# Second attention by row tile: statistics, power, norm, turn, keys and queries one tile at a time

## What was changed

Tile 1's statistics read the output bank with no wait for the copy, and the copies of both tiles to `x` wait until the statistics have been read. Each tile has its own average, epsilon and power (128x1 each), and the norm is one instruction with both operations. Tile 0 is turned as soon as it is normed, then come the two mask matmuls, two fillers and tile 1's turn. Keys are projected in two blocks of 128 columns in banks of their own, and queries are taken in the order 0, 1. The first similarity matmuls now wait for both queries and for key block 0, the next for key block 1. The fillers around the turns are placed anew; the number ahead of the softmax stays 5.

```diff
@@ gpsimd
-            norm_rstd(2)
+            pool.wait_ge(s_b_ve0, 1)
+            nc.gpsimd.tensor_tensor(rstd[:, 0:1], ve[:, 0:1], neghalf[:, 0:1], ALU.pow).then_inc(s_b_rstd0, 1)
+            pool.wait_ge(s_ve, 2)
+            nc.gpsimd.tensor_tensor(rstd[:, 1:2], ve[:, 1:2], neghalf[:, 0:1], ALU.pow).then_inc(s_rstd, 1)
@@ vector
             nc.vector.bn_stats(stats[:, 0, :], y_banks[1][0]).then_inc(s_bn, 1)
+            dve.wait_ge(s_bn, 2 * TILES + 1)
+            nc.vector.bn_aggr(mv[:, 0, :], stats[:, 0, :]).then_inc(s_b_mv, 1)
+            dve.wait_ge(s_b_mv, 1)
+            ts(ve[:, 0:1], mv[:, 0, 1:2], LN_EPS, None, ALU.add).then_inc(s_b_ve0, 1)
             dve.wait_ge(s_y_psum[1], 2)
-            dve.wait_ge(s_x[1], 2)
             nc.vector.bn_stats(stats[:, 1, :], y_banks[1][1]).then_inc(s_bn, 1)
-            norm_moments(2)
-            norm_centre(2)
-            norm_apply(2)
+            dve.wait_ge(s_bn, 2 * TILES + 2)
+            nc.vector.bn_aggr(mv[:, 1, :], stats[:, 1, :]).then_inc(s_mv, 1)
+            dve.wait_ge(s_mv, 3)
+            ts(ve[:, 1:2], mv[:, 1, 1:2], LN_EPS, None, ALU.add).then_inc(s_ve, 1)
+
+            def b_normed(t):
+                dve.wait_ge(s_b_rstd0, 1) if t == 0 else dve.wait_ge(s_rstd, 2)
+                dve.wait_ge(s_x[t], 2)
+                ts(normed[:, t], x[:, t], mv[:, t, 0:1], rstd[:, t:t + 1], ALU.subtract, ALU.mult).then_inc(s_normed[t], 1)
+
+            def b_key(t):
+                dve.wait_ge(s_b_k_psum, t + 1)
+                ts(kTb[:, t * P:(t + 1) * P], b_keys[t], hd("bk"), -CAUSAL_SCALE, ALU.add, ALU.mult).then_inc(s_b_kT, 1)
+
+            b_normed(0)
+            b_normed(1)
             dve.wait_ge(s_b_tT_psum, 2)
-            nc.vector.tensor_copy(tT[:, P:], ring[3][:, 0:P]).then_inc(s_b_tT_dve, 1)
-            dve.wait_ge(s_b_k_psum, 1)
-
-            ts(kTb[:], ring[1][:, 0:SEQ], hd("bk"), -CAUSAL_SCALE, ALU.add, ALU.mult).then_inc(s_b_kT, 1)
+            nc.vector.tensor_copy(tT[:, P:], b_rows[1]).then_inc(s_b_tT_dve, 1)
+            b_key(0)
+            b_key(1)
@@ scalar
-            take_second(1)
-            act.wait_ge(s_bn, 2 * TILES + 1)
-            nc.scalar.copy(x[:, 0], y_banks[1][0]).then_inc(s_x[0], 1)
+            for t in range(TILES):
+                act.wait_ge(s_y_psum[t], 2)
+                act.wait_ge(s_bn, 2 * TILES + t + 1)
+                nc.scalar.copy(x[:, t], y_banks[1][t]).then_inc(s_x[t], 1)
             act.wait_ge(s_b_tT_psum, 1)
-            nc.scalar.copy(tT[:, 0:P], yb[:, 0:P]).then_inc(s_b_tT_act, 1)
+            nc.scalar.copy(tT[:, 0:P], b_rows[0]).then_inc(s_b_tT_act, 1)
+            b_query(0)
+            b_query(1)
@@ tensor
             spin(SPINS_LATE)
-            for t in range(TILES):
-                pe.wait_ge(s_normed[t], 2)
-                nc.tensor.transpose((yb, ring[3])[t][:, 0:P], normed[:, t], ident).then_inc(s_b_tT_psum, 1)
-            spin(SPINS_HOP)
-            pe.wait_ge(s_b_tT_act, 1)
-            pe.wait_ge(s_b_tT_dve, 1)
-            mm(ring[1][:, 0:SEQ], lt("wkb"), tT[:]).then_inc(s_b_k_psum, 1)
-            for t in LONG_FIRST:
-                mm(b_queries[t], lt("wqb"), tT[:, t * P:(t + 1) * P]).then_inc(s_b_q_psum, 1)
+            b_turn(0)
+            pe.wait_ge(s_x[1], 2)
             mm(yb[:, P:SEQ], hf("identb"), hf("maskb"), True, False)
             mm(ring[3][:, 0:P], hf("identb"), hf("maskb"), True, False)
-            pe.wait_ge(s_b_qT, 1)
+            spin(SPINS_TILE)
+            b_turn(1)
+            pe.wait_ge(s_b_tT_act, 1)
+            b_project_key(0)
+            b_project_query(0)
+            pe.wait_ge(s_b_tT_dve, 1)
+            b_project_query(1)
+            b_project_key(1)
+            pe.wait_ge(s_b_qT, 2)
             pe.wait_ge(s_b_kT, 1)
             mm(yb[:, 0:P], qTb[:, P:], kTb[:, 0:P], False, False)
+            pe.wait_ge(s_b_kT, 2)
             mm(yb[:, P:SEQ], qTb[:, P:], kTb[:, P:], False, True).then_inc(s_b_sim, 1)
-            pe.wait_ge(s_b_qT, TILES)
             mm(ring[3][:, 0:P], qTb[:, 0:P], kTb[:, 0:P], False, True).then_inc(s_b_sim, 1)
```

More of the change, by code:

```diff
@@ L70 @@
 SUMMED_BY_ACT = 1
-LONG_FIRST = (1, 0)
-SPINS_START, SPINS_COPY, SPINS_QUERIES, SPINS_X, SPINS_HOP, SPINS_NORM, SPINS_EXP = 17, 6, 4, 3, 3, 3, 5
-SPINS_SIMS, SPINS_LATE, SPINS_MEANS, SPINS_GATES, SPINS_DOWN = 14, 14, 4, 3, 4
+LAST_ORDER = (1, 0)
+SPINS_START, SPINS_COPY, SPINS_QUERIES, SPINS_X, SPINS_HOP, SPINS_NORM = 17, 6, 4, 3, 3, 3
+SPINS_SIMS, SPINS_LATE, SPINS_TILE, SPINS_SIM, SPINS_MEANS, SPINS_GATES, SPINS_DOWN = 14, 14, 2, 5, 4, 3, 4
 UNITS = [1, 2, 5, 3, 4, 6]
@@ L117, in hybrid_layer @@
         s_tT_psum, s_tT = sem("tT_psum"), sem("tT")
-        s_b_tT_psum, s_b_tT_act, s_b_tT_dve = sem("b_tT_psum"), sem("b_tT_act"), sem("b_tT_dve")
+        s_b_mv, s_b_ve0, s_b_rstd0, s_b_tT_psum, s_b_tT_act, s_b_tT_dve = [
+            sem("b_" + n) for n in ("mv", "ve0", "rstd0", "tT_psum", "tT_act", "tT_dve")]
         s_ebias, s_gate_sums_psum, s_gate_sums, s_xT_psum, s_xT, s_centred, s_score = [
@@ L251, in hybrid_layer @@
         ends_out = yb[0:HEADS * ENDS, 0:VW]
+        b_rows = [ring[0][:, 0:P], two[:, 0, 0:P]]
+        b_queries = [tr[:, 0:P], ring[0][:, 0:P]]
+        b_keys = [ring[1][:, 0:P], two[:, 1, 0:P]]
         b_sims = [ring[3][:, 0:P], yb[:, 0:SEQ]]
-        b_queries = [tr[:, 0:P], ring[0][:, 0:P]]
         job_banks = ring + [tr]
@@ L284, in _ @@
                     sp.dma_start(wdn4[to, r], wdn[rows, chunks, :]).then_inc(s_l_down_weights, 16)
-            sp.wait_ge(s_x[LONG_FIRST[0]], 4)
-            sp.dma_start(out[P:SEQ, :], x[:, LONG_FIRST[0]]).then_inc(s_stored, 16)
+            first = LAST_ORDER[0]
+            sp.wait_ge(s_x[first], 4)
+            sp.dma_start(out[first * P:(first + 1) * P, :], x[:, first]).then_inc(s_stored, 16)
             sp.wait_ge(s_stored, TILES * 16)
@@ L385, in _ @@
             experts(0)
-            norm_rstd(2)
+            pool.wait_ge(s_b_ve0, 1)
+            nc.gpsimd.tensor_tensor(rstd[:, 0:1], ve[:, 0:1], neghalf[:, 0:1], ALU.pow).then_inc(s_b_rstd0, 1)
+            pool.wait_ge(s_ve, 2)
+            nc.gpsimd.tensor_tensor(rstd[:, 1:2], ve[:, 1:2], neghalf[:, 0:1], ALU.pow).then_inc(s_rstd, 1)
             norm_rstd(3)
-            last_experts(LONG_FIRST)
+            last_experts(LAST_ORDER)
         @block.vector
@@ L650, in _ @@
             nc.vector.bn_stats(stats[:, 0, :], y_banks[1][0]).then_inc(s_bn, 1)
+            dve.wait_ge(s_bn, 2 * TILES + 1)
+            nc.vector.bn_aggr(mv[:, 0, :], stats[:, 0, :]).then_inc(s_b_mv, 1)
+            dve.wait_ge(s_b_mv, 1)
+            ts(ve[:, 0:1], mv[:, 0, 1:2], LN_EPS, None, ALU.add).then_inc(s_b_ve0, 1)
             dve.wait_ge(s_y_psum[1], 2)
-            dve.wait_ge(s_x[1], 2)
             nc.vector.bn_stats(stats[:, 1, :], y_banks[1][1]).then_inc(s_bn, 1)
-            norm_moments(2)
-            norm_centre(2)
-            norm_apply(2)
+            dve.wait_ge(s_bn, 2 * TILES + 2)
[11 more added lines that the diff above has]
+            b_normed(1)
             dve.wait_ge(s_b_tT_psum, 2)
-            nc.vector.tensor_copy(tT[:, P:], ring[3][:, 0:P]).then_inc(s_b_tT_dve, 1)
-            dve.wait_ge(s_b_k_psum, 1)
-            ts(kTb[:], ring[1][:, 0:SEQ], hd("bk"), -CAUSAL_SCALE, ALU.add, ALU.mult).then_inc(s_b_kT, 1)
-            for i, t in enumerate(LONG_FIRST):
+            nc.vector.tensor_copy(tT[:, P:], b_rows[1]).then_inc(s_b_tT_dve, 1)
+            b_key(0)
+            b_key(1)
+            for i, t in enumerate(LAST_ORDER):
                 dve.wait_ge(s_b_sim, i + 1)
@@ L750, in last_experts @@
                 gated(5)
-                close(LONG_FIRST[0])
-            last_experts(LONG_FIRST)
+                close(order[0])
+            last_experts(LAST_ORDER)
         @block.scalar
@@ L839, in _, with b_query @@
             experts(0)
-            take_second(1)
-            act.wait_ge(s_bn, 2 * TILES + 1)
-            nc.scalar.copy(x[:, 0], y_banks[1][0]).then_inc(s_x[0], 1)
-            act.wait_ge(s_b_tT_psum, 1)
-            nc.scalar.copy(tT[:, 0:P], yb[:, 0:P]).then_inc(s_b_tT_act, 1)
[L847 to L850, removed]
+            for t in range(TILES):
+                act.wait_ge(s_y_psum[t], 2)
+                act.wait_ge(s_bn, 2 * TILES + t + 1)
+                nc.scalar.copy(x[:, t], y_banks[1][t]).then_inc(s_x[t], 1)
+            def b_query(t):
+                act.wait_ge(s_b_q_psum, t + 1)
+                activate(qTb[:, t * P:(t + 1) * P], b_queries[t], ACT.Identity, bias=hd("bq")).then_inc(s_b_qT, 1)
+            act.wait_ge(s_b_tT_psum, 1)
+            nc.scalar.copy(tT[:, 0:P], b_rows[0]).then_inc(s_b_tT_act, 1)
+            b_query(0)
+            b_query(1)
+            for i, t in enumerate(LAST_ORDER):
                 act.wait_ge(s_b_min, i + 1)
@@ L898, in last_experts @@
                 activate(hs[:, 5], hl[:, 5], ACT.Square).then_inc(s_l_sq_act, 1)
[L899 to L903, removed]
```

(32 more changed lines are left out.)

## The program it belongs to

```python
x = x + attn_a(layernorm(x))      # 16 heads of 64, one shared key and value head, null keys
x = x + ffn(layernorm(x))         # 8 experts, top 2, and a shared expert
x = x + attn_b(layernorm(x))      # the second attention: one head of 128, causal
x = x + ffn(layernorm(x))

def attn_b(x, Wq, bq, Wk, bk, Wv, bv):
    Q = x @ Wq.T + bq
    K = x @ Wk.T + bk
    V = x @ Wv.T + bv
    s = where(causal, Q @ K.T / sqrt(128), -inf)
    return softmax(s) @ V
```

## The kernel as it stood

| | us |
|---|---|
| time before, median of 3 runs (70.81 to 71.39) | 71.23 |
| the profiled execution's own time | 71.54 |
| span of its slowest core (all cores 67.9 to 69.5) | 69.5 |
| granted clock, every core | 1.0 (full speed) |
| PE busy | 61.8 (89%) |
| DVE busy | 44.1 (63%) |
| ACT busy | 33.1 (48%) |
| POOL busy | 25.8 (37%) |

### Its profile

How to read it: one execution, slowest core, us unless ns; L and a number is a source line. 1 busy time by engine, 2 the same in 40 slices (tenths; PEclk the granted TensorE clock), 3 DMA queues, 4 the chain that set the end, 5 groups by cost and what they waited for, 6 DMA issues and landing times.

```text
span 69.5 us, 1636 instructions; the slowest of 8 cores (67.9 to 69.5 us)
## 1 busy us (share of the span) xinstructions
PE 61.8 (89%) x602; PEld 50.3 (72%) x602; DVE 44.1 (63%) x148; ACT 33.1 (48%) x86; POOL 25.8 (37%) x58
## 2 busy tenths in 40 slices
PE   3989999779879979999999989999958999999950
PEld 2648998478658967897899857778936967777830
DVE  0073178799489499419653686999554439799820
ACT  2502117971945979930000234396202454699820
POOL 5600019999893804997000077300040001560000
DMA  0849770000079900101101111000000000000002
GB/s 0 166 84 332 221 269 31 0 0 5 9 123 157 199 12 19 28 19 28 37 10 28 28 25 32 0 0 9 0 0 0 0 0 0 0 0 0 9 0 76
DMA packets 3944, 3.40 MB, mean 49 GB/s; under 512 B 2272, under 2 KB 3424, under 8 KB 3936
## 3 DMA queue, kind: packets, MB, share of 16 engines
q1 hardware_dynamic: 3504, 2.38, 13.0%
q0 software_dynamic: 144, 0.85, 6.9%
q10 hardware_dynamic: 288, 0.07, 0.4%
HBM read 3.62 MB, written 0.13 MB: 54 GB/s over the span
## 4 chain that ended last, share of the span: by engine, by line
PE 73%; ACT 6%; DVE 6%; issue 5%; DMA 4%; POOL 2%; DVEq 0%; ACTq 0%
PE ring L908 27%; PE two L908 17%; PE yb L908 10%; PE tr L908 5%; DMA x_sb<-in_x 4%; PE tr L1025 3%; PE ring L1146 3%; ACT qsq L771 3%; PE ring L1055 2%; POOL rstd L307 1%; ACT p L792 1%; PE ring L1281 1%; POOL p L332 1%; DVE kn L477 1%; PE ring L1245 1%
## 5 line engine op out<-in xcount | busy, mean ns | idle before, releaser
L908 PE MATMUL ring<-idle 128*128 128x256 bf16 x59 | 9.6, 322 | 1.1 <-DVE idle L423 1.1
L307 POOL TENSOR_TENSOR rstd<-ve,neghalf 128x2 f32<-128x2 f32 x3 | 2.1, 705 | 21.7 <-DVE ve L408 21.7
L321 POOL TENSOR_TENSOR rn<-ss,neghalf 128x8 f32<-128x8 f32 x4 | 6.6, 1647 | 7.3 <-DVE ss L493 7.3
L908 PEld LDWEIGHTS ring<-idle 128*128 128x128 bf16 x59 | 6.7, 116 | 2.7 <-DVE idle L423 1.1
L908 PE MATMUL two<-vals,p 128*64 128x65 f32 x192 | 6.9, 225 | 0.2 <-POOL p L332 0.2
L792 ACT ACTIVATE p<-ring,shift 128x508 f32<-128x508 f32 x8 | 5.1, 684 | 3.7 <-PE ring L908 3.7
L908 PEld LDWEIGHTS two<-vals,p 128*64 128x64 f32 x192 | 6.1, 137 | 0.9 <-issue 0.6
L908 PE MATMUL ring<-q,k_hi 128*128 128x508 f32 (+3 forms) x14 | 5.2, 380 | 1.0 <-issue 1.0
L332 POOL TENSOR_SCALAR_AFFINE_SELECT p<-p 128x128 f32<-128x128 f32 (+1 forms) x16 | 4.3, 294 | 4.3 <-ACT p L792 4.1
L908 PE MATMUL ring<-q,k_lo 128*128 128x508 f32 (+3 forms) x14 | 4.9, 371 | 0.0
L819 ACT COPY x_sb<-ring 128x128 f32<-128x128 f32 x1 | 0.3, 267 | 8.8 <-PE ring L908 8.8
(11 more groups left out here) (253 smaller groups left out, 161.5 us busy)
## 6 DMA issues: line engine op xcount, KB each, us to landing
half<-in_half POOLq DMA_DIRECT2D x1, 832.0 KB, 8.5
wout<-in_wout SPq DMA_DIRECT2D x1, 512.0 KB, 6.3
late<-in_late SPq DMA_DIRECT2D x1, 396.0 KB, 7.7
wdn<-half SPq DMA_DIRECT2D x24, 16.0 KB, 1.8
wq<-in_wq SPq DMA_DIRECT2D x2, 128.0 KB, 4.1
wq<-in_wq SPq DMA_DIRECT2D x1, 256.0 KB, 4.2
kvw<-in_kvw SPq DMA_DIRECT2D x1, 129.5 KB, 4.0
x_sb<-in_x SPq DMA_DIRECT2D x1, 128.0 KB, 3.0
```

Source lines behind the costliest of these rows:

```text
L307: nc.gpsimd.tensor_tensor(rstd[:], ve[:], neghalf[:, 0:TILES], ALU.pow).then_inc(s_rstd, 1)
L321: nc.gpsimd.tensor_tensor(rn[:, g].rearrange("p t h -> p (t h)"), ss[:, g, 1].rearrange("p t h -> p (t h)"), neghalf[:], ALU.pow).then_inc ...
L908: return nc.tensor.matmul(out_, lhsT, rhs, start=start, stop=stop, skip_group_check=True)
```

## Measured

Change in run time: -1.2%.

The changed kernel takes 70.35 us (median of 4 runs, 70.30 to 70.54), the kernel before 71.31 us (4 runs, 70.81 to 71.52): ratio 0.9875, 95% interval 0.9842 to 0.9908, or 0.9 us faster (0.66 to 1.13). The profiled execution took 70.35 us with a span of 68.6 us on its slowest core, 69.5 before. The granted clock lies at 0.994 or above on every core.

The account below looks back on a forecast made before the run. One serial chain across the engines, from the last expert matmul to the similarities, was taken to bound the kernel; 0.2 us from tile 1's earlier turn and 0.5 from the projections made 0.7 us less: 70.6 us, range 70.15 to 71.25.

Parts of the forecast that it names:

- The sum: From the last expert matmul to the similarities: 0.2 + 0.5 = 0.7 us less, or 0.55 us with a dearer single-column power.
- what follows: Work behind the first similarity matmul: the same work, which should shift rigidly.
- The projections: Key and query projections: query 1 starts 0.2 us earlier and takes 0.39 us; together with its start worth 0.5 us.
- Tile 1's turn: Transpose of tile 1 behind its norm: at about 51.58, 0.2 us earlier than before.
- The fused norm: Norm behind tile 1's power: lets tile 1 turn 0.2 us earlier, because tile 0 is out of its way.
- The single column's power: Power of one tile on GpSimd: estimated at 550 ns, with tile 1's done at 51.24, as before.
- The account of the statistics: VectorE ahead of the powers: tile 0's average and epsilon first, tile 1 behind; tile 1's epsilon done at 50.61.
- key 0 and query 0 run beneath tile 1's copy: TensorE projections: tile 0's key and query run during tile 1's copy, so query 1 goes first once that has landed.
- The way to the other side: Powers and hand-offs queue on GpSimd and VectorE; tile 1 comes 0.3 us later: 71.5 us; slower by over 1%: chance 0.08.

Follow-up runs that it names:

- the first experiments: Four runs that each undo one part of the change or do one part alone, timed on one chip against the kernel before, 71.38 us there.

## Afterwards

### Why the prediction was right

**The sum.** Forecast were 70.6 us and 0.7 us less; measured 70.35 us against 71.31, ratio 0.9875 (0.9842 to 0.9908). From the end of the last expert matmul to the first similarity matmul the kernel took 4.64 to 4.66 us before and takes 3.97 to 3.98 now, on every core: 0.67 us, and what follows, 15.5 to 15.6 us, moved rigidly as forecast. That stretch is the main cause of the gain: it is shorter because keys and queries are projected tile by tile, tile 1's statistics no longer wait for a copy, and tile 0 is turned well ahead of tile 1. About 0.24 us more lies between the core's span and the device time, a term that the forecast did not have and whose cause is open (see the last section).

| kernel | tile 0 turned | tile 1 turned | stretch |
|---|---|---|---|
| before | 2.30 | 2.49 | 4.65 |
| statistics from the bank alone | 2.01 | 2.21 | 4.36 |
| projections by tile alone | 2.30 | 2.49 | 4.41 |
| both | 2.01 | 2.21 | 4.13 |
| after | 1.71 | 2.31 | 3.97 |
| after, joint projections | 1.71 | 2.31 | 4.46 |
| after, one power | 2.35 | 2.84 | 4.46 |
| the same, turns close together | 2.35 | 2.61 | 4.46 |

(us after the end of the last expert matmul; "turned" is the start of the transpose.)

**The projections (forecast 0.5 us) were right as a whole.** Query 1 no longer stands behind a 256-column key matmul. With the projections put back alone the stretch grew from 3.97 to 4.46: 0.49 us. Query 1 started 3.02 us after the last expert matmul (forecast 3.06). Its row in the trace, though, is 0.49 us long, and the forecast had taken 0.39 from query 0's. Query 0's weights load while the matmul ahead of it runs (51.71, its matmul at 51.82). Query 1 waits for its copy, its weight load and its matmul start together (52.12), and its row is 0.49 us long, as key 0's is in the kernels with projections by tile alone (0.48) and with one power (0.49), where the two start together as well. So the forecast of 0.2 us from the earlier start and 0.5 us from the shorter matmul came out as 0.27 (3.29 to 3.02) and 0.40 us (0.89 to 0.49), and the sum held.

**Tile 1's turn (forecast 0.2 us earlier) came 0.18 us earlier, in part by luck.** Forecast was a turn 2.28 us after the last expert matmul, measured 2.31, from two errors that nearly cancel: the second power ended at 1.87 us instead of 1.94 (1.92 for the joint one before), and from there to the turn it took 0.44 us instead of 0.34. Of the 0.18 us, 0.05 is the earlier end of the power and 0.13 the path behind it, 0.57 us before, when tile 1's norm stood behind tile 0's; that much is as forecast. The fused norm itself shortens nothing: from the power's end to tile 0's turn it is 0.44 us with it and 0.38 before, since the subtraction used to run during the power. The single column's power took 0.57 us where 0.55 had been estimated.

The account of the statistics was incomplete. The forecast gave no gain to reading tile 1's statistics from the output bank, since its own schedule put tile 0's average and epsilon between the two statistics. With only the statistics taken from the bank, the stretch fell by 0.28 us and tile 1 was turned at 2.21, earlier than in the full change. The separate powers and their order on VectorE then gave 0.10 us of that back for tile 1.

**What the separate powers buy is tile 0's head start.** With all keys in one matmul the similarities start 2.15 us after tile 1's turn (2.49 + 2.15 = 4.64 before, 2.21 + 2.15 = 4.36 with the statistics from the bank alone, 2.31 + 2.15 = 4.46 in the changed kernel with that matmul put back). With projections by tile two paths compete. Tile 0's takes 2.11 us from its turn, through its copy, key 0, query 0 and the two query biases, which start 0.27 us apart on ScalarE (2.30 + 2.11 = 4.41, 2.01 + 2.11 = 4.12, and 2.35 + 2.11 = 4.46 in both kernels with one power). Tile 1's takes 1.66 us in the changed kernel (2.31 + 1.66 = 3.97), through its copy, query 1 and its bias. With tile 0 turned 0.19 to 0.49 us ahead, in four kernels, tile 0's path set the end; in the changed kernel, where it is 0.60 us ahead, tile 1's does. The difference of the two paths, 0.45 us, is an estimate of the head start that is needed, and a slightly low one: at 0.49 us it would give 2.84 + 1.66 = 4.50, and 4.46 was measured.

That is why projections by tile were worth 0.24 us alone, with 0.19 us of head start, and 0.49 in the changed kernel with 0.60: the forecast's "key 0 and query 0 run beneath tile 1's copy" rested on a gap that it had not priced. It is also why moving tile 1's turn from 2.84 to 2.61 in the kernel with one power changed nothing. That kernel also shows what the order on VectorE is worth: with one power and all else as in the change tile 0 is turned 0.64 us later (2.35) and the stretch is 0.49 us longer, but 0.27 us of the delay comes from tile 0's average standing between the two statistics. Against one power in the better order (2.01, stretch 4.13) the separate powers, with the norm and turns that go with them, bring 0.15 us.

**Shares.** In the order in which the runs added them: statistics from the bank 0.28 us, projections by tile 0.24, and 0.15 for separate powers, fused norm and new order of turns, masks and fillers. The last three were not run apart, so how they share the 0.15 is open; together they turn tile 0 0.30 us earlier (2.01 to 1.71) and tile 1 0.10 later.

**The way to the other side** (two powers and more hand-offs turn tile 1 0.3 us later than before) did not come about: tile 1 is turned 0.18 us earlier. The cost it spoke of shows only against the kernel with the statistics from the bank and one power, at 0.10 us.

**The order of the two readers of a bank.** With the statistics first and the copy behind them the stretch is 0.28 us shorter, because the copy then runs beside the averages and the power. The Trainium skill, "PSUM — Partial Sum Buffer", in its section "PSUM bank collisions raise a hardware error", says that ScalarE and VectorE must not access one bank in the same quadrant (group of 32 partitions) at once, two reads included, and that such accesses are to be guarded by semaphores. So only the order of the two was free to choose. No run here shows a collision.

### What to carry to other kernels

Where two tiles pass one engine in turn, ask for the gap between them: work issued for the first tile ahead of the second hides only if the first is early by at least that work (here the first tile still set the end at 0.49 us, and no longer at 0.60), and the same edit was worth 0.24 or 0.49 us depending on it. When a bank is both measured and copied, let the reader on the critical path go first. Measure a change of half a microsecond in a 70 us kernel by a stretch between two fixed events on every core: over the eight cores of one execution the stretches agreed within 0.02 us, where the run times scattered by several tenths.

### What the runs showed of the hardware

- Independent statistics of 128 columns on VectorE start 0.22 us apart although each record is 0.28 to 0.30 us long; an average that waits for the statistics before it starts 0.33 us after them. In the order statistics, statistics, average, average, epsilon the joint power started 0.92 us after the last expert matmul, in the order statistics, average, statistics, average, epsilon at 1.19: 0.27 us for the same five operations.
  The Trainium skill, "VectorE: DVE Perf Modes", section "The DRAIN you can't avoid", reports that semaphores between VectorE operations cost nothing extra in its chain of copies, and adds that an operation that is not held starts earlier. In this chain the wait does cost, and the measurement decides: 0.33 against 0.22 us behind the same statistics, though the two that follow are different operations, so 0.11 us for the wait is an estimate.
- A power of one column on GpSimd takes 0.57 us, of two 0.70, of eight 1.65: most of a small one is fixed, and two single ones end 1.17 us after the first began. The second starts 0.60 us after the first; that is 0.04 us after the first has ended and 0.08 after its own epsilon, and the first too started 0.08 after its epsilon, so GpSimd need not be what spaces them.
- The device time minus the slowest core's span is not the same for all kernels. Averaged over runs it is 1.98 us for the kernel before (71.41 - 69.43, in the 27 runs beside the first experiments) and 1.74 for the kernel after (70.39 - 68.65, 4 runs): 0.24 us of the measured gain outside the span. It is 1.73 to 1.79 with the projections joint again and in both kernels with one power, 1.78 with the statistics from the bank alone, and 2.09 with projections by tile alone. Averaged over cores and the same runs, the span itself fell from 68.79 to 68.02 us, near the 0.67 of the stretch. What makes the part outside the span differ stays open.
